# Ten of sixteen second GELU evaluations written back to their PSUM bank, and the bank released by VectorE

**Profiler page.** How to read it: one execution, slowest core, us unless ns; L and a number is a source line. 1 busy time by engine, 2 the same in 40 slices (tenths; PEclk the granted TensorE clock), 3 DMA queues, 4 the chain that set the end, 5 groups by cost and what they waited for, 6 DMA issues and landing times.

```text
span 310.8 us, 4840 instructions
## 1 busy us (share of the span) xinstructions
PE 268.4 (86%) x1281; PEld 197.9 (64%) x1281; DVE 272.0 (88%) x679; ACT 213.9 (69%) x608; POOL 224.0 (72%) x206
## 2 busy tenths in 40 slices
PE   0878988999989989899989988999889989989950
PEld 0344856686667856586658756786658758768830
DVE  0889777989989998999989998999899996998793
ACT  3358784885769675787587866877478868697632
POOL 1524567598978984798588975988488868978851
PEclk9997787999999999999999999999999999999995
DMA  7950005200250125000700052002600061007000
GB/s 211 420 234 4 0 0 163 111 2 0 79 197 0 37 75 197 1 2 36 270 0 0 34 178 94 0 0 71 236 2 1 34 229 46 1 36 272 1 35 34
DMA packets 8756, 25.96 MB, mean 84 GB/s; under 512 B 1184, under 2 KB 2208, under 8 KB 8736
## 3 DMA queue, kind: packets, MB, share of 16 engines
q1 hardware_dynamic: 8304, 25.53, 23.0%
q10 hardware_dynamic: 432, 0.20, 0.2%
HBM read 23.49 MB, written 2.23 MB: 83 GB/s over the span
## 4 chain that ended last, share of the span: by engine, by line
DVE 37%; PE 21%; issue 17%; POOL 16%; ACT 4%; DMA 2%; POOLq 0%; SPq 0%; DVEq 0%; ACTq 0%
POOL acc L420 9%; DVE h_lo L821 7%; DVE ym L836 4%; DVE err_f L1040 3%; PE hp L1461 3%; POOL norm_guard L445 3%; DVE ties L919 2%; PE hp L1463 2%; PE hp L1462 2%; PE yp L1488 2%; DMA xt<-in_x_chan 2%; POOL h_lo L425 2%; PE yp L1481 2%; PE yp L1482 2%; PE ca L1379 2%
## 5 line engine op out<-in xcount | busy, mean ns | idle before, releaser
L580 ACT ACTIVATE h_hi<-hp 128x512 fp32r<-128x512 f32 x128 | 76.8, 600 | 59.9 <-PE yp L1488 32.2
L821 DVE TENSOR_TENSOR h_lo<-h_full,h_hi 128x512 fp32r<-128x512 f32 x80 | 87.1, 1097 | 0.0
L420 POOL TENSOR_TENSOR acc<-acc,ym 128x512 f32<-128x512 f32 x54 | 77.4, 1433 | 11.4 <-DVE ym L836 9.9
L586 ACT ACTIVATE h_full<-hp 128x512 f32<-128x512 f32 x128 | 77.2, 603 | 0.0
L425 POOL TENSOR_TENSOR h_lo<-h_full,h_hi 128x512 fp32r<-128x512 f32 x48 | 67.3, 1405 | 5.8 <-ACT h_full L586 5.7
L1461 PE MATMUL hp<-x1t_hi,w_hi 128*128 128x512 f32 x128 | 57.1, 446 | 0.6 <-DVE w_lo L816 0.5
L1481 PE MATMUL yp<-h_hi,w_hi 128*128 128x512 f32 x128 | 53.2, 416 | 0.0
L1462 PE MATMUL hp<-x1t_hi,w_lo 128*128 128x512 f32 x128 | 51.4, 402 | 0.0
L1463 PE MATMUL hp<-x1t_lo,w_hi 128*128 128x512 f32 x128 | 51.4, 402 | 0.0
L1482 PE MATMUL yp<-h_hi,w_lo 128*128 128x512 f32 x128 | 50.6, 396 | 0.0
L1488 PE MATMUL yp<-h_lo,w_hi 128*128 128x512 f32 x128 | 44.4, 432 | 2.6 <-DVE h_lo L821 2.4
(11 more groups left out here) (178 smaller groups left out, 497.8 us busy)
## 6 DMA issues: line engine op xcount, KB each, us to landing
combb<-comb_dram SPq DMA_DIRECT2D x32, 512.0 KB, 5.2
xt<-in_x_chan SPq DMA_DIRECT2D x4, 520.0 KB, 8.4
xtok<-in_x_tok SPq DMA_DIRECT2D x4, 512.0 KB, 7.7
out_dev<-xtok SPq DMA_DIRECT2D x7, 256.0 KB, 2.1
combb<-in_w1t SPq DMA_DIRECT2D x2, 512.0 KB, 11.3
combb<-in_w2t SPq DMA_DIRECT2D x2, 512.0 KB, 12.9
out_dev<-xtok SPq DMA_DIRECT2D x2, 128.0 KB, 1.7
cst<-in_consts SPq DMA_DIRECT2D x1, 169.0 KB, 5.3
```

The source lines that it names most:

```text
L420: pool.tensor_tensor(acc[parity][:], acc[parity][:], ym[:, (e - 1) % YM_RING, :], ALU.add).then_inc(y_added[(e - 1) // 2], 1)
L580: act.activation(h_hi[:, n % H_RING, :], hp[n % H_BANKS][:], ACT.Gelu)
L586: act.activation(h_full[:, n % FULL_RING, :], hp[n % H_BANKS][:], ACT.Gelu).then_inc(h_full_set[n // FB], 1)
L821: dve.tensor_tensor(h_lo[:, n % H_RING, :], h_full[:, n % FULL_RING, :], h_hi[:, n % H_RING, :].bitcast(F32), ALU.subtract).then_inc(h_lo_ ...
```

**Old kernel.**

| what | value |
|---|---|
| time, median of 3 runs | 313.52 us (311.72 to 315.89) |
| profiled execution, time | 312.98 us |
| profiled execution, span | 310.8 us, mean granted TensorE clock 0.967 |
| TensorE (PE) busy | 268.4 us, 86% |
| VectorE (DVE) busy | 272.0 us, 88% |
| ScalarE (ACT) busy | 213.9 us, 69% |
| GpSimd (POOL) busy | 224.0 us, 72% |

**Computes.**

```python
# memory layer, a scan over 8 chunks: M carries from one to the next
outputs = jnp.einsum('bci,boi->bco', chunk, M)
err = value_gen(outputs).mean(axis=1) - jnp.einsum('boi,bi->bo', M, k_mean)
M_new = alpha * M + eta * err[:, :, None] * k_mean[:, None, :]
M_new = gate * M_new + (1.0 - gate) * M
# then scaled down where its norm is above MAX_NORM
x = _layernorm(x + value_gen(outputs))
# experts, per token; comb holds two nonzero weights of eight
rw, sel = jax.lax.top_k(probs, K)
h = jax.nn.gelu(jnp.einsum('nc,efc->enf', xf, w1), approximate=False)
y = jnp.einsum('enf,ecf->enc', h, w2)
out = jnp.einsum('enc,ne->nc', y, comb)
x = _layernorm(x + out)
```

**Patch.** For the ten blocks whose low part VectorE makes, ScalarE's second evaluation is written back into the block's own `hp` bank, and VectorE reads it from there. TensorE's wait for a bank changes with it: where the earlier block is one of the ten, it waits for VectorE's low part, otherwise for ScalarE as before. The six blocks of GpSimd still go through `h_full`, whose ring keeps its size. New semaphores count VectorE's low parts of experts 1 to 6 apart from GpSimd's. VectorE's order changes in four places: in the first pass the low part of block 3 goes ahead of the error; in the passes after it, that of block 0 goes ahead of the copy of the routing weights, that of block 7 ahead of the error rows, and that of block 9 ahead of the weighting of expert 3.

```diff
--- before.py
+++ after.py
@@ -265,6 +265,7 @@
         w1_mm = sems("w1_mm", E)
         h_full_set = sems("h_full_set", E)
         h_lo_set = sems("h_lo_set", E)
+        h_lo_odd = {e: sem(f"h_lo_odd{e}") for e in range(1, E - 1)}
 
         w2_mm = pairs("w2_mm", E)
         y_weighted = pairs("y_weighted", E)
@@ -281,6 +282,18 @@
         def wait_event(eng, pair_sems, k, n, g):
 
             eng.wait_ge(pair_sems[k // 2], g * min(2, n - k // 2 * 2) + (k % 2 + 1))
+
+        def on_vector(n):
+
+            return n % FB == 1 or n // FB in (0, E - 1)
+
+        def wait_low(eng, n, p):
+
+            e = n // FB
+            if e in (0, E - 1):
+                eng.wait_ge(h_lo_set[e], of_block(n, p))
+            else:
+                eng.wait_ge(h_lo_odd[e] if on_vector(n) else h_lo_set[e], p + 1)
 
         def of_block(n, p):
 
@@ -578,11 +591,15 @@
                 elif not (isinstance(p, int) and p == 0):
                     wait_event(act, w2_mm, m // FB, E, p - 1)
                 act.activation(h_hi[:, n % H_RING, :], hp[n % H_BANKS][:], ACT.Gelu)
+                if on_vector(n):
+
+                    act.activation(hp[n % H_BANKS][:], hp[n % H_BANKS][:], ACT.Gelu).then_inc(h_full_set[n // FB], 1)
+                    return
                 m, same = earlier(n, FULL_RING, BLOCKS)
                 if same:
-                    act.wait_ge(h_lo_set[m // FB], of_block(FB - 1, p))
+                    wait_low(act, m, p)
                 elif not (isinstance(p, int) and p == 0):
-                    act.wait_ge(h_lo_set[m // FB], of_block(FB - 1, p - 1))
+                    wait_low(act, m, p - 1)
                 act.activation(h_full[:, n % FULL_RING, :], hp[n % H_BANKS][:], ACT.Gelu).then_inc(h_full_set[n // FB], 1)
 
             def normalise(i, src, dst, done, g, sums=None):
@@ -818,8 +835,8 @@
             def h_low(n, p):
 
                 dve.wait_ge(h_full_set[n // FB], of_block(n, p))
-                dve.tensor_tensor(h_lo[:, n % H_RING, :], h_full[:, n % FULL_RING, :],
-                                  h_hi[:, n % H_RING, :].bitcast(F32), ALU.subtract).then_inc(h_lo_set[n // FB], 1)
+                dve.tensor_tensor(h_lo[:, n % H_RING, :], hp[n % H_BANKS][:], h_hi[:, n % H_RING, :].bitcast(F32),
+                                  ALU.subtract).then_inc(h_lo_set[n // FB] if n // FB in (0, E - 1) else h_lo_odd[n // FB], 1)
 
             def weigh(e, p, parity):
 
@@ -1164,8 +1181,8 @@
             row_terms(0, 1)
             row_gaps(0, 1)
             row_variance(0, 1)
+            h_low(3, 0)
             errors(1)
-            h_low(3, 0)
             error_high(1)
             error_low(1)
             shift(0, 1)
@@ -1219,8 +1236,8 @@
                     scaled_outputs(g)
                 if u:
                     decayed_scale(g)
+                h_low(0, p)
                 comb_rows(p)
-                h_low(0, p)
                 h_low(1, p)
                 weigh(7, p - 1, 1 - parity)
                 if c:
@@ -1251,9 +1268,9 @@
                     error_high(g)
                     error_low(g)
                 weigh(1, p, parity)
+                h_low(7, p)
                 if u:
                     error_rows(g)
-                h_low(7, p)
                 weigh(2, p, parity)
                 if u:
                     new_memory(g)
@@ -1263,9 +1280,9 @@
                 r2_stats(p - 1)
                 if c:
                     x1_variance(g)
+                h_low(9, p)
                 weigh(3, p, parity)
                 row_sums(2, p - 1)
-                h_low(9, p)
                 row_terms(2, p - 1)
                 row_gaps(2, p - 1)
                 h_low(11, p)
@@ -1457,7 +1474,12 @@
                     done, count = ((coef_in, RATE_STEPS), (gate_tanh, STAT_STEPS), (krow_set, STAT_STEPS))[n]
                     pe.wait_ge(done, count)
                 part = slice(k * P, (k + 1) * P)
-                wait_earlier_block(pe, h_full_set, n, H_BANKS, p)
+                m, same = earlier(n, H_BANKS, BLOCKS)
+                if same or not (isinstance(p, int) and p == 0):
+                    if on_vector(m):
+                        wait_low(pe, m, p if same else p - 1)
+                    else:
+                        pe.wait_ge(h_full_set[m // FB], of_block(m, p if same else p - 1))
                 pe.matmul(hp[n % H_BANKS][:], w1_hi[:, e, part], x1t_hi[parity][:], start=True, stop=False)
                 pe.matmul(hp[n % H_BANKS][:], w1_lo[:, e, part], x1t_hi[parity][:], start=False, stop=False)
                 pe.matmul(hp[n % H_BANKS][:], w1_hi[:, e, part], x1t_lo[parity][:], start=False, stop=True).then_inc(w1_mm[e], 1)
@@ -1483,7 +1505,8 @@
 
             def second_low(e, p):
 
-                pe.wait_ge(h_lo_set[e], of_block(FB - 1, p))
+                for n in range(FB * e, FB * e + FB):
+                    wait_low(pe, n, p)
                 for k in range(FB):
                     last = pe.matmul(yp[e % Y_BANKS][:], w2_hi[:, e, k, :], h_lo[:, (FB * e + k) % H_RING, :], start=False, stop=(k == FB - 1))
                 last.then_inc(w2_mm[e // 2], 1)
```

**Predicted.** It took a dependence loop between TensorE and VectorE, each in fixed order, as the bound. Five full passes add 25 to 29 us, the others 3 to 5: 313.5 + 31 = 344 us; predicted 343 us, range 322 to 358.

**Effect.** Run time went up by 20.5%.

The changed kernel takes 377.46 us (median, 372.41 to 378.19), against 312.62 us before (310.48 to 315.89): a ratio of 1.205, 95% interval 1.187 to 1.223. It is slower by 64.8 us. The profiled execution has a span of 375.7 us and a mean granted TensorE clock of 0.892, against 0.967 before. One kernel comes out faster or slower with the mean clock that an execution is granted (the one before took 307.3 us at 0.978 and 313.2 us at 0.952), so a difference of a few us is judged between executions of like clock.

The account below looks back on a forecast made before the run.

Parts of the forecast that it names:

- The operand in PSUM takes the contention out of the low part; at most 34 us of busy time.: VectorE's 80 low parts, 1097 ns on the mean, avoid contention with a PSUM operand: at most 34 us less busy time.
- TensorE waits ahead of blocks 3, 10 and 12, and the hidden layer, the error and the norm stand behind them.: With three hp banks, TensorE's block n + 3 waits for VectorE's late low part of n; block 3 slips from 144.15 to 146.7.
- These cost 5 to 6 us a pass.: Delays at blocks 3, 10 and 12 together add 5 to 6 us to a 33.5 us pass, all on the pass-to-pass chain.
- The three terms: Row statistics about 1.8 us later (block 3), memory update about 1.9 us (block 10), some 2.5 us lost at block 12.
- Five full passes at that price, 25 to 29 us, and 3 to 5 us for the first and the last two together.: Whole loop: five full passes add 25 to 29 us; the first and last two, with less VectorE work between, 3 to 5.
- The strongest other side: VectorE, busy 88%, is the limit; TensorE's stalls fall into slack: 298 us. Faster by over 2% was given 0.13.

**Why the prediction missed its size.**

The main cause of the outcome: TensorE may refill one of three PSUM banks only when VectorE has made the low part, and VectorE comes to it late in its fixed order. That put 60.0 us of waits ahead of the blocks' first matmuls where there were 0.6 us, on the chain that runs from pass to pass; behind some of them TensorE's clock fell to half, which has at least 14.5 us of the loss. The kernel went from 312.6 to 377.5 us. That it would be slower was forecast (79% for slower by over 2%); the time, 343 us with a range of 322 to 358, was too low by 34 us.

Point by point:

- *The operand in PSUM takes the contention out of the low part; at most 34 us of busy time.* It held. The low part went from 1097 to 676 ns on the mean, its longest from 1794 to 692 ns, and VectorE's busy time from 272.0 to 241.2 us. The Trainium skill, "SBUF — State Buffer", section "Who interferes with whom", says that a VectorE instruction with two SBUF inputs contends with GpSimd instructions that read SBUF, and one with at most one SBUF input, outside VectorE's 2-port modes, does not. The traces agree: with the second SBUF operand gone no low part took over 692 ns. With the late waits left in and the SBUF operand put back, the kernel took 387.5 us, so the relief is worth about 10 us in time, and nothing in the full passes, 44.3 us each either way.
- *TensorE waits ahead of blocks 3, 10 and 12, and the hidden layer, the error and the norm stand behind them.* It held in the main. In the full passes TensorE waited 2.97 to 3.09 us ahead of each of blocks 10 and 12 and up to 1.50 us ahead of block 3, and also, not priced, 0.45 us ahead of blocks 0 and 6 in most of them, and about 1 us ahead of block 4; these were waits for the low parts of 7, 9, 0, 15, 3 and 1. With the banks of blocks 7 and 9 alone released by ScalarE again the kernel took 338.3 us; with those of 0, 1 and 15 as well, 316.7 us, against 310.2 us of the kernel before on the same chip.
- *These cost 5 to 6 us a pass.* This is the step that failed: a full pass got longer by 10.2 us (34.1 to 44.3). The three terms (1.8, 1.9 and 2.5 us, which add up to 6.2) left out that TensorE's clock falls with the waits. They priced every matmul behind a wait as it stood in the trace of before, where the granted clock was 1.00 throughout the pass. In the changed kernel TensorE comes out of the longest wait at 1.2 GHz and stays there for 5.3 us; a 128x512 matmul takes 0.63 us instead of 0.40. With TensorE kept busy in the waits by matmuls that add nothing, the kernel took 363.0 us, 14.5 us less. Its full passes in which the clock stayed at 1.00 were 6.1 to 6.4 us longer than before, which is what the three terms add up to; the other 4 us a pass are the clock. That the sum came so close is partly luck, since 2 us or so of the 9 us of waits in a pass stand where it names none, ahead of blocks 4, 6 and 0.
- *Five full passes at that price, 25 to 29 us, and 3 to 5 us for the first and the last two together.* Both too low, the first by the step above: the five took 51 us more. The others took 14 us more, 7.2 us of it between pass 0 and pass 1. The longest wait there was 2.63 us ahead of block 0 of pass 1, for the low part of block 15, which the prediction doesn't name. How much of the 14 us is the clock stays open: in the run with TensorE kept busy these stretches were not shorter, but the added matmuls stood in them too, where the waits were shorter or absent.
- *The strongest other side: VectorE is the real limit and half of the 34 us come back (298 us; half of 34 would give 296.5).* It was not so. VectorE, 88% busy before, hardly had to wait for TensorE's experts (2.5 us ahead of its weightings); now it waits 24.6 us there, TensorE waits 60.0 us for it, and VectorE fell to 64% busy.

The order of VectorE's instructions, the other suspect, has no part that shows: alone in the kernel before it gave 314.6 us against 313.7 us.

On the clock, the Trainium skill, "TensorE: Matmul & The Clock Gate", Part 1, says that TensorE's clock passes at half rate unless activity releases it. The traces agree: 0.50 behind the wait of 3.09 us, 1.00 in the same place once the wait was filled. The Trainium skill, on the same page, section "Terms", prices the time at half rate at one half of it; from the mean clocks (0.892 of 375.7 us, 0.967 of 310.8 us) that is an estimate of 81 less 21 us at half rate, so 30 us. The run with TensorE kept busy gave back 14.5 us; what kept it from giving back more was not separated.

Still open: how much of the last few us with five blocks back hangs on the waits ahead of blocks 6 and 14, and how much of the first and last passes' 14 us is the clock.

**What to carry to other kernels.**

A PSUM bank that the evicting engine frees is a short loan; when its release moves to an engine with a long fixed order, look up where that engine comes to it, and compare that with where TensorE refills the bank. An operand in PSUM in place of a second one in SBUF saved 31 us of VectorE's busy time here, but the banks that VectorE releases too late took more than that back: with five of ten blocks in the bank the kernel was about 2% slower, with all ten 20%. And where a wait on TensorE is added, price what follows it at half clock too.

**What the runs showed of the hardware.**

TensorE fell to half clock around waits of 1 to 3 us, and the length of a wait alone did not decide it. In one pass of the changed kernel, waits of 1.50 and 1.06 us, 2.1 us from the start of one block to that of the next, were followed by 3.3 us at 0.50; in the kernel with the banks of blocks 7 and 9 released by ScalarE again, waits of 1.52 and 1.06 us at the same blocks were not, the clock staying at 1.00. One of 3.09 us ended at 0.50 and was followed by 5.3 us of it, while one of 2.97 us in the same pass was followed by matmuls at 0.39 to 0.40 us, and one of 2.97 us at the same block of the next pass by matmuls at 0.63 us:

```profile
232.72 0.69 PE L1483 MATMUL hp<-x1t_hi,w_hi 128*128 128x512 f32 x1 [2.97 <-DVE h_lo L838]
```

Matmuls with a zero stationary tile, added into a bank whose sum was still open, kept the granted clock at 1.00 around the filled waits, at 0.23 us each from start to start. ScalarE's evaluation of a 128x512 tile in place in its PSUM bank took 607 ns, against 603 ns into SBUF.
